# Context copies inside the quantising, earlier first scores, and a split last routing group in a two-layer transformer kernel

**Profile.** How to read it: one execution, slowest core, us unless ns; L and a number is a source line. 1 busy time by engine, 2 the same in 40 slices (tenths; PEclk the granted TensorE clock), 3 DMA queues, 4 the chain that set the end, 5 groups by cost and what they waited for, 6 DMA issues and landing times.

```text
span 699.2 us, 15027 instructions
## 1 busy us (share of the span) xinstructions
PE 574.9 (82%) x5231; PEld 443.5 (63%) x5232; DVE 407.6 (58%) x1230; ACT 354.5 (51%) x707; POOL 187.9 (27%) x354
## 2 busy tenths in 40 slices
PE   3899887767889899988998988898768639999940
PEld 1566665554667576666766756675645539999940
DVE  2799873444665566766557857657742514555535
ACT  1466552355476546527645644765342526566613
POOL 4023221011220221123233223223231233434433
PEclk9999998999999999999999999999876959999985
DMA  4389931110155235415514623550044011111123
GB/s 130 110 285 298 208 90 45 45 45 12 35 133 130 58 80 133 108 26 141 138 48 98 141 68 77 138 138 12 1 128 137 13 42 43 46 48 46 45 91 105
DMA packets 30727, 64.93 MB, mean 93 GB/s; under 512 B 5556, under 2 KB 16572, under 8 KB 30668
## 3 DMA queue, kind: packets, MB, share of 16 engines
q1 hardware_dynamic: 28524, 59.73, 33.3%
q0 software_dynamic: 2144, 4.43, 2.1%
HBM read 50.36 MB, written 13.78 MB: 92 GB/s over the span
## 4 chain that ended last, share of the span: by engine, by line
PE 64%; DVE 10%; issue 7%; POOL 7%; DMA 5%; ACT 4%; SPq 1%; POOLq 0%; DVEq 0%; ACTq 0%
PE ps L614 13%; PE ps L627 12%; PE ps L841 9%; PE ps L848 5%; PE ps L609 4%; DMA t<-in_x 4%; PE ps L602 4%; POOL rstd L440 3%; PE ps L731 2%; PE ps L563 2%; PE ps L517 2%; PE ps L543 2%; DVE ctxT L1131 1%; PE ps L756 1%; POOL t L472 1%
## 5 line engine op out<-in xcount | busy, mean ns | idle before, releaser
L440 POOL TENSOR_TENSOR rstd<-vare,minus_half 128x1 f32<-128x1 f32 x80 | 44.1, 551 | 280.3 <-DVE vare L1119 279.4
L627 PE MATMUL ps<-ring,PT 125*64 125x128 f32 x1536 | 98.5, 281 | 0.3 <-DVE route L1213 0.3
L614 PE MATMUL ps<-ctxT,t 128*64 128x500 f32 x384 | 94.2, 615 | 0.6 <-ACT qbias L902 0.6
L627 PEld LDWEIGHTS ps<-ring,PT 125*64 125x64 f32 x1536 | 87.1, 141 | 11.8 <-issue 8.0
L841 PE MATMUL ps<-ctxT 128*128 128x128 f32 x560 | 71.2, 282 | 0.0
L841 PEld LDWEIGHTS ps<-ctxT 128*128 128x128 f32 x560 | 67.5, 198 | 0.4
L609 PEld LDWEIGHTS ps<-kc,P 128*125 128x125 f32 x384 | 46.3, 191 | 23.5 <-issue 15.3
L609 PE MATMUL ps<-kc,P 128*125 128x128 f32 x384 | 55.2, 289 | 6.7 <-ACT P L961 5.6
L602 PE MATMUL ps<-kc,ring 125*128 125x125 f32 x384 | 55.9, 296 | 5.4 <-DVE ctxT L1131 3.5
L902 ACT ACTIVATE PT<-ps 125x512 f32<-125x512 f32 x64 | 38.0, 597 | 41.2 <-PE ps L609 38.6
L1019 ACT ACTIVATE ctxT<-ring 128x512 f32 x70 | 40.1, 621 | 36.7 <-PE ps L841 32.8
(11 more groups left out here) (234 smaller groups left out, 1119.8 us busy)
## 6 DMA issues: line engine op xcount, KB each, us to landing
ring<-in_ctx SPq DMA_DIRECT2D x16, 1344.0 KB
P<-mask_scaled SPq DMA_DIRECT2D x32, 375.0 KB, 5.5
routed<-zeros SPq DMA_DIRECT2D x4, 1950.0 KB, 12.3
ring<-in_ctx SPq DMA_DIRECT2D x16, 156.0 KB
ctxT<-routed SPq DMA_DIRECT2D x35, 65.0 KB, 1.8
wdown<-in_L_ffn_Wdown SPq DMA_DIRECT2D x4, 512.0 KB, 3.8
ring<-expert_out SPq DMA_DIRECT2D x3, 512.0 KB
t<-in_x SPq DMA_DIRECT2D x32, 28.0 KB
```

Source lines behind the costliest of these rows:

```text
L440: nc.gpsimd.tensor_tensor(rstd[:, v:v + 1], vare[:, v:v + 1], minus_half[:], ALU.pow).then_inc(LN[k]["rs"], 1)
L614: m = nc.tensor.matmul(ps[HALF * b:HALF * (b + 1), third, 0:4 * SP], q[:, HALF * b:HALF * (b + 1)], ctxT[:, t % RINGT, b, 4 * SP * third:4 ...
L627: m = nc.tensor.matmul(P_PV[HALF * b:HALF * (b + 1), :], PT[0:SP, c, HALF * b:HALF * (b + 1)], ctx_in[t % RING][0:SP, SC * b + c, :], star ...
```

**Starting point.**

| | before |
|---|---|
| median of 3 runs (lowest to highest) | 707.54 us (705.8 to 708.27) |
| profiled execution, its own time | 701.1 us |
| its span | 699.2 us |
| TensorE busy | 574.9 us (82%) |
| TensorE weight loads | 443.5 us |
| VectorE busy | 407.6 us (58%) |
| ScalarE busy | 354.5 us (51%) |
| GpSimd busy | 187.9 us (27%) |
| mean granted TensorE clock | 0.932 |

**Computes.**

```python
x = _layernorm(x + _L0_attn_ref(x, ...))               # 16 heads of 8, softmax, projection
x = _layernorm(x + _L0_xattn_ref(x, ctx, ctx, mask))   # softmax(x ctx^T * scale + mask * NEG) ctx
x = _layernorm(x + _L0_ffn_ref(x, ...))                # x rounded to float8 and back, one 128x128 product
x = _layernorm(x + _L1_attn_ref(x, ...))               # q, k, v = W2 gelu(W1 x); causal scores without softmax
x = _layernorm(x + _L1_xattn_ref(x, ctx, ...))         # softmax attention on the same context
x = _layernorm(x + _L1_ffn_ref(x, ...))                # 8 experts, the best 2 of each token: (silu(g) * u) Wdown
```

**Modification.** The diff does this. (1) VectorE copies context slices 1 and 4 of the next tile inside `quantise` of the present one. (2) TensorE does all six context groups and the scores of two thirds before the small transposes (`P_TR`), the last third after them; VectorE takes the maximum of the first scores before the third normalisation; the order of the value products, of the hidden product and of the second scores changes; the second cross-attention gets an accumulator of its own. (3) Routing groups are (0, 4), (4, 4), (8, 4), (12, 3), (15, 1); the placing of a group moves to the step after it, and scatters move to other steps. (4) At the start the constants have a semaphore of their own, the first two tiles are loaded from ScalarE's queue, an Exp runs early, and the mask is loaded and scaled later.

```diff
+        CHOICES = [(0, 4), (4, 4), (8, 4), (12, 3), (15, 1)]
+        CLOSES = {first + width - 1: g for g, (first, width) in enumerate(CHOICES)}
...
-            nc.sync.dma_start(kc[:], consts).then_inc(w_a, 16)
+            nc.sync.dma_start(kc[:], consts).then_inc(w_k, 16)
...
-                if e >= QT and live(e) and e // QT < T // QT:
-                    if s == QT + 4:
-                        pool.wait_ge(RS["zero"], Z_ALL)
-                    scatter(range(QT * (e // QT - 1) + e % QT, QT * (e // QT - 1) + e % QT + 1))
+                if s == QT + 4:
+                    pool.wait_ge(RS["zero"], Z_ALL)
+                if QT <= e < 3 * QT:
+                    scatter([e - QT])
+                if s in (T, T + 1):
+                    scatter([8 + 2 * (s - T)])
...
+                if s in (T, T + 1):
+                    scatter([9 + 2 * (s - T)])
+                if s == T + 2:
+                    scatter(range(12, 15))
+                if s == T + 3:
+                    scatter([15])
             for s in STEPS:
                 fused(s)
-            scatter(range(T - QT, T))
...
-            pe.wait_ge(w_a, W_A)
+            pe.wait_ge(w_k, 16)
...
                     context(t, 0)
+                    context(t, 1)
                 if live(e):
                     pe.wait_ge(RS["xT"], e + 1)
                     nc.tensor.matmul(P_LG, rT, wg[:], start=True, stop=True).then_inc(RS["lg"], 1)
                 if live(t):
-                    for n in range(1, 4):
+                    for n in range(2, 6):
                         context(t, n)
+                    pe.wait_ge(TR["act"], s + 1)
+                    wait(pe, YS["p"], d)
+                    pe.wait_ge(XS["ctA"], 4 * t + 3)
+                    scores(XS, there[:, X0T, :], t, 0)
+                    pe.wait_ge(XS["ctD"], 2 * t + 2)
+                    scores(XS, there[:, X0T, :], t, 1)
                 if s <= T + 1:
...
                     m.then_inc(TR["pe"], 1)
                 if live(t):
-                    for n in range(4, 6):
-                        context(t, n)
+                    pe.wait_ge(XS["ctA"], 4 * t + 4)
+                    scores(XS, there[:, X0T, :], t, 2)
...
-                if live(t):
-                    pe.wait_ge(TR["act"], s + 1)
-                    wait(pe, YS["p"], d)
-                    pe.wait_ge(XS["ctA"], 4 * t + 3)
-                    scores(XS, there[:, X0T, :], t, 0)
-                    pe.wait_ge(XS["ctD"], 2 * t + 2)
-                    scores(XS, there[:, X0T, :], t, 1)
-                    pe.wait_ge(XS["ctA"], 4 * t + 4)
-                    scores(XS, there[:, X0T, :], t, 2)
...
                 if live(x):
-                    if live(c):
-                        pe.wait_ge(CS["res"], c + 1)
-                    elif live(e):
-                        pe.wait_ge(RS["lb"], e + 1)
-                    for third in range(2):
+                    for third in range(3):
                         values_of(YS, x, third)
+                    if s == T + 2:
+                        counting(3)
...
-                if live(x):
-                    values_of(YS, x, 2)
-                if live(c):
-                    pe.wait_ge(CS["xT"], c + 1)
-                    for n in range(3):
-                        m = nc.tensor.matmul(P_H[:, 128 * n:128 * (n + 1)], w1[:, n, :], X3T, start=True, stop=True)
-                    m.then_inc(CS["h"], 1)
...
-                    for third in range(2):
-                        scores(YS, q2T, d, third)
+                    scores(YS, q2T, d, 0)
+                if live(c):
+                    pe.wait_ge(CS["xT"], c + 1)
+                    for n in range(3):
+                        m = nc.tensor.matmul(P_H[:, 128 * n:128 * (n + 1)], w1[:, n, :], X3T, start=True, stop=True)
+                    m.then_inc(CS["h"], 1)
+                if live(d) and s <= T:
+                    scores(YS, q2T, d, 1)
...
-            act.wait_ge(w_a, W_A)
+            act.wait_ge(pads, 1)
+            for i in range(2):
+                for b in range(2):
+                    nc.scalar.dma_start(t128[0][HALF * b:HALF * b + N, i, :],
+                                        a["x"][2 * i + b:2 * i + b + 1, :, :].rearrange("b n c -> (b n) c")
+                                        ).then_inc(x_ld[i], 16)
+            act.wait_ge(pads, 2)
+            nc.scalar.activation(act_nudge[:], minus_half[:], ACT.Exp)
+            act.wait_ge(w_k, 16)
...
-                if live(c):
-                    act.wait_ge(CS["xt"], c + 1)
-                    wait(act, CS["h"], c)
-                    copy(X3T, P_X3T, CS["xT"])
...
                     nc.scalar.activation(P[0][:], P[0][:], ACT.Exp, bias=small[:, v, 1:2], scale=SCALE_X,
                                          accum_out=small[:, v, 2:3]).then_inc(XS["p"], 1)
                 if live(c):
+                    act.wait_ge(CS["xt"], c + 1)
+                    wait(act, CS["h"], c)
+                    copy(X3T, P_X3T, CS["xT"])
                     act.wait_ge(CS["h"], c + 1)
...
...
-                if live(t):
-                    copy_context(t, 1)
+                if t == 0:
+                    copy_context(t, 1)
...
-                if live(t):
-                    copy_context(t, 4)
+                if t == 0:
+                    copy_context(t, 4)
+                if live(c) and not live(t):
+                    third_moments()
+                    third_normal()
...
                     nc.vector.tensor_scalar(small[:, v, 1:2], small[:, v, 0:1], -SCALE_X, None, ALU.mult).then_inc(XS["nb"], 1)
+                    if live(c):
+                        third_moments()
+                        third_normal()
...
-                if e > 0 and e % QT == 0 and live(e):
-                    weigh(e // QT - 1)
-                if live(e) and e % QT == QT - 1 and s < T + 3:
-                    choose(e // QT)
+                if e in CLOSES and e < 3 * QT:
+                    choose(CLOSES[e])
+                if e - 1 in CLOSES and e <= 3 * QT:
+                    place_rows(CLOSES[e - 1])
+                    weigh(CLOSES[e - 1])
...
                 if live(t):
-                    quantise(t, range(0, 4))
+                    quantise(t, range(0, 2))
+                if live(t) and live(t + 1):
+                    copy_context(t + 1, 1)
+                if live(t):
+                    quantise(t, range(2, 4))
                 if live(c):
                     dve.wait_ge(CS["r2"], c + 1)
                     moments(5, z5, c)
                     spread(5, c)
+                if live(t) and live(t + 1):
+                    copy_context(t + 1, 4)
                 if live(t):
                     quantise(t, range(4, 6))
                 if live(c):
                     normal(5, X[:, c, :], z5, c, CS["x4"])
-                if live(e) and e % QT == QT - 1:
-                    place_rows(e // QT)
+                if e in CLOSES and e < 3 * QT:
+                    difference(CLOSES[e])
```

More of the change, by code:

```diff
@@ L258, in program, with choice_of @@
         RN = 20
+        CHOICES = [(0, 4), (4, 4), (8, 4), (12, 3), (15, 1)]
+        CLOSES = {first + width - 1: g for g, (first, width) in enumerate(CHOICES)}
+        def choice_of(t):
+            return next(g for g, (first, width) in enumerate(CHOICES) if first <= t < first + width)
         ES = group("e", "w1 xt xT g u si h dn ix y nu ex w nm c2 x last")
@@ L321, in _ @@
             assert len(weights) * 16 == W_C
-            for i in range(U):
+            for i in range(2, U):
                 load_x(i)
-            sp.wait_ge(mk_sc, 1)
-            nc.sync.dma_start(mask_dram, mask_sc.rearrange("b c p -> b (c p)")).then_inc(mk_out, 16)
+            nc.sync.dma_start(mask_in, a["mask_Bx1xS2_fk0"].rearrange("b o s -> b (o s)")).then_inc(mk_in, 16)
             for i in range(U, T):
                 load_x(i)
+                if i == U:
+                    sp.wait_ge(mk_sc, 1)
+                    nc.sync.dma_start(mask_dram, mask_sc.rearrange("b c p -> b (c p)")).then_inc(mk_out, 16)
                 for dst, src in weights[4 * (i - U):4 * (i - U + 1)]:
@@ L420, in _ @@
             last.then_inc(setup, 1)
+            pool.wait_ge(w_a, W_A)
             def step_a(r, u):
@@ L522, in step_a @@
                     pe.wait_ge(a_xT, j + 1)
+                    if isinstance(j, int) and j == 0:
+                        pe.wait_ge(w_a, W_A)
                     wait(pe, a_oT, i - 4)
@@ L619, in values_of @@
             def values_of(G, t, third):
+                acc = P_PV if G is XS else P_PV2
                 if third == 1:
@@ L643, in counting @@
             def counting(g):
+                w = CHOICES[g][1]
                 pe.wait_ge(RS["dv"], RN * (g + 1) + 13)
[L645 to L648, removed]
+                nc.tensor.matmul(P_NUM[:, 0:w * EX], kc[:, K_LT:K_LT + 128], picked[:, 0:w].rearrange("p t e -> p (t e)"), start=True, stop=False)
```

(123 more changed lines are left out.)

50 lines of the change are left out of this document (17 added, 33 removed).

**Predicted.** The prediction took the sixteen fused steps, TensorE busy nine tenths, and both ends as where the change acts. Fused steps 8, routing 3, end 6, start 3, less 2 for hand-overs: 18 us off 707.5, 689 us (679 to 700).

**Outcome.** The edit saved 4.0% of the run time.

| | before | after |
|---|---|---|
| median of 4 runs each | 706.67 us | 677.08 us |
| lowest to highest | 701.86 to 708.27 us | 675.75 to 678.7 us |
| profiled execution, its own time | 701.1 us | 676.99 us |
| its span | 699.2 us | 675.1 us |

The ratio after to before is 0.9596, 95% interval 0.9557 to 0.9634: faster by 4%.

What follows compares the result with a forecast made beforehand.

Steps and rivals of the forecast that it cites:

- the main mechanism of the fused steps: Start of each fused step: TensorE does context transposes and two thirds of the scores before needing the quantised tile.
- Ordinary steps: Sixteen fused steps of about 23.5 us: net gain 0.5 us a step, 8 us in all.
- The early term: First scores of a fused step: complete 2 us earlier, before most of it is given back.
- The way to a slower kernel: Fused steps: late hidden product holds up probability copies 1.2 us more, 19 us over sixteen; 714 us, chance of slower 0.06.
- The order that the prediction counted as a loss: VectorE in fused steps: maximum before the third normalisation, making that tile, its transposition and hidden product about 1.5 us later.
- The routing steps: Three steps where placing routed rows stood ahead of VectorE's first context copy, 1.3 us; moving it gives 3 us.
- The end: After the last choice: two scatters follow instead of eight, with a last group of one tile; 6 us.
- The table of blocks: At the end: the table, ending near 560 us, becomes the limit once only two scatters follow the last choice.
- The start: Kernel start, first transpose at 8.50 us: small wait and early loads give 3 us, VectorE still awaiting all weights.
- The 2 us taken off for waits at new hand-overs: Whole kernel: extra waits at the new hand-overs, 2 us subtracted from the 20 us sum.
- the part given back: Fused steps: third normalised tile, its transposition and hidden product come about 1.5 us later, behind the maximum.

**Why the prediction was too small.**

The prediction was 689 us (679 to 700), 18 us less than 707.5; the measured median is 677.08 us, 29.6 us less than the 706.67 us of the kernel before, and 2 us outside the range. The direction held, and so did the main mechanism of the fused steps, work ahead of a wait; the sum was too small, and two of its reasons were wrong, as told below.

**The main cause.** TensorE no longer waits at the start of a step for the quantised tile. Before, it stood idle 1.3 us there in every step, because behind the first four of six groups of context transposes nothing else was in its order ahead of the transposition of that tile. After, the last context groups and two thirds of the scores stand ahead of them, and the copy that these need from VectorE is made inside the quantising. Both halves are needed: with the copies alone put back the kernel took 734.05 us, with the scores alone put back 739.2 us, each slower than the 705.03 us of the kernel before on that chip, against 677.08 us with both. Over twelve steps of the fused stage, from the maximum of the first scores of tile 3 to that of tile 15, the gain is 19.6 us in the traces. TensorE's listed waits there fell from 22.9 us (15.8 of them for the quantised tile) to 9.7 us. The change also gave the second cross-attention an accumulator of its own and reordered more of the step; what these gave by themselves was not measured.

**The step that failed: the sum left out the clock.** It put the gain of the fused steps at 0.5 us each, 8 us over 16 steps, by counting waits alone, and gave nothing for matmuls that run at the lower clock. In the trace before, four of the twelve steps hold a stretch at 1.2 GHz behind that 1.3 us wait, 1.2 us lost at each, 4.7 us together; in the trace after there is none in the twelve steps. That the wait was the reason is shown: with eight idle transposes put into it, and nothing else changed in the kernel before, all four stretches were gone, the twelve steps took 286.5 instead of 291.9 us (the two routing steps among the four gave back 1.5 us each), and the median fell from 705.03 to 701.01 us, ratio 0.9943 (0.9905 to 0.9981). The Trainium skill, page "TensorE: Matmul & The Clock Gate", section "Part 1: The HAM clock gate (the "warmup" mystery)", says that this array has two clocks, 1.2 and 2.4 GHz, chosen by how busy it has been of late. The traces agree: eight context transposes behind the wait took 1.93 us at the lower clock and 1.07 us at the higher.

The prediction's sum was 8 us for the fused steps, 3 for routing, 6 for the end and 3 for the start, less 2. The traces show 9.7 us for the fused steps at full clock (11.6 us over twelve steps, less 1.9 us in the first three), 3.2 for routing, 5.9 for the end, 1.1 for the start, and 4.7 us more for the clock, less 0.6 us in blocks and tail. That is the 24.1 us between the two traces within 0.1 us; the clock is the largest miss.

The remaining 5.5 us of the 29.6 lie between the traced run of the kernel before and its median. Its runs spread from 697.4 us (mean granted clock 0.937) to 710.56 us (0.918) on one chip. The profiled one, at 0.932 and 701.1 us, was 5.6 us under its median; the one after lay within 0.1 us of its own. That more stretches of low clock in the slower runs are the reason is argued from those means, not seen in traces of theirs.

**The other terms.**

- Ordinary steps, 0.5 us predicted: 0.97 us measured (23.5 to 22.5 us), 11.6 us over twelve steps. The first scores were to be complete 2 us earlier: from the value products to the next maximum it is 11.76 instead of 14.26 us, 2.5 us. Of this 1.5 us were to be given back, as the third normalisation now comes behind the maximum: from the maximum to the value products it is 10.78 instead of 9.25 us, 1.5 us. The early term was the one mis-sized. The first three steps went the other way by 1.9 us together, with a mean granted clock of 0.84 instead of 0.91 between 110 and 190 us. In the traces of the kernel before, the changed one and the variants other than the two slower than before, these three steps took 66.9 and 67.3 us where that clock was 0.93 and 0.91, and 69.2 to 70.9 us where it was 0.84 to 0.86; what made it low there, no run isolates.
- The prediction said that the gelu table load waits for the hidden product. It does not: in the trace after it starts at 376.82 us, and the product at 377.41 us. The way to a slower kernel that the prediction named (714 us, a late product holding up two table loads, the gelu and every copy of the probabilities) leaned on this, and did not come. What does hold the product back is the exponential: with the third normalisation moved ahead of the maximum it waited 1.0 us a step for a ScalarE copy behind that exponential, and the kernel took 683.43 us. The order that the prediction counted as a loss is the better one.
- The routing steps, 3 us predicted: 3.2 us for the two that lie in the twelve steps (2.55 us above an ordinary step at full clock before, 0.94 us after). The reason given, that the placing of the routed rows was moved from ahead of the first context copy, was wrong: with the placing put back where it was the time was 674.41 us, no slower. What counts is that the copy no longer stands behind it.
- The end, 6 us predicted: with the last routing group whole again the kernel took 684.55 us, so the split is worth 7.5 us, 7.9 us by the traces; from before to after they show 5.9 us net between the last maximum and the first block. The table of blocks, which the prediction made the next limit, was not: it was ready at 540.9 us, and the last scatter and its landing (540.66 us plus 2.4 us) still are.
- The start, 3 us predicted: the first transposition came 3.5 us earlier (4.96 instead of 8.50 us), but later in that stage TensorE waits 4.6 instead of 2.6 us for tiles of x that are still being loaded (0.80, 2.72 and 1.04 us against 1.50 and 1.11 us), and 1.9 us are left where the context transposes begin (113.8 instead of 115.7 us), 1.1 us at the first maximum.
- The 2 us taken off for waits at new hand-overs between engines were not there as a separate loss; the one new wait of TensorE among those listed, 0.55 us for the third normalised tile, was in the part given back.

**What to carry to other kernels.**

Where an engine waits a little at the same place in every step, look for work in its own order that depends on nothing in that wait, and check that what this work needs from another engine does not itself stand behind the wait; one half without the other can be slower than neither. Look at the granted clock behind each such wait and in the spread of the runs: here a wait of 1.3 us cost 1.2 to 1.5 us more in the matmuls behind it in four of twelve steps, so that its removal paid twice there. When bookkeeping stands ahead of a critical copy, it is enough to move the copy; and before calling an order wasteful, read what the next engine has queued ahead of the result.

**What the runs showed of the hardware.**

- From 190 to 460 us TensorE's clock fell behind idle times as short as 1.3 us, but not behind each: in the kernel before in four of twelve steps, in the variant with the copies put back (waits of 2.4 to 3.3 us) in most, and in the one with the scores put back (two waits of 1.3 to 1.5 us a step) in nearly each. There it did not fall in the changed kernel, with no wait above 0.6 us, nor with one of 1.0 us a step in the variant with the normalisation first, nor behind the two waits of 1.5 us that were left in the kernel before with its other wait filled. A fall cost 1.2 us in the ordinary steps of the kernel before, and 1.6 us (26.7 against 25.1 us a step) in the variant with the copies put back.
- Extra work on an idle TensorE shortened a kernel: eight transposes of 0.13 us each in the wait of the kernel before gave 4.0 us of 705 by the medians, 1.3 to 6.7 us by the interval, and 5.4 us over twelve steps in the trace, whose whole span, though, was no shorter (700.5 against 699.2 us).
- In the fused steps a ScalarE table load did not wait for the operand of the activation that it serves: the load ran from 376.82 us, the gelu started at 378.38 us when its product was ready. At the start of the kernel before it was otherwise: the first load came at 9.04 us, behind the transposition of 8.50 us whose result its activation reads. The Trainium skill, page "ScalarE: Activation LUTs", section "What ACT_TABLE_LOAD costs", gives 1283 ns for the load. The trace agrees, with 1.28 us.
